# Other copiers for the gates, last attention products ahead of the turn of x1, batches 2 and 3 turned together

## The chip, the cores and the metric

One Trainium2 chip, eight cores; each core computes 4 of the 32 batches and exchanges nothing with the others. The metric is the device time of the slowest core in microseconds. Five engines run their own instruction streams and wait for each other through semaphores: TensorE (PE, with its weight loads, PEld), VectorE (DVE), ScalarE (ACT), GpSimd (POOL) and SyncE (SP), which here only starts transfers.

## What is computed

A gated cross-attention block and a gated mixture of experts, in float32:

```python
x = x + tanh(g_xattn) * xattn(layernorm(x), ctx)      # x: 32 x 100 x 128, 16 heads of 8, causal
x = x + tanh(g_ffn) * ffn(layernorm(x))
# xattn: softmax(q k^T / sqrt(8)) v, then @ Wo.T + bo; causal, so 100 of 1444 context rows matter
# ffn: 8 experts, hidden 256, erf gelu; all are computed for all tokens, and the two with the
#      highest logits are summed with the softmax of their logits
```

The experts and the router read the turned x1n; the residual added at the end is the turned x1.

## The kernel before

**Attention.** A unit is 8 of the 16 heads of one batch; there are 8 units, u = 0 to 7, two for each batch. For each unit TensorE makes masked scores (mask_scores, scores), VectorE takes row maxima (maximum), TensorE turns the maxima (turn_max), ScalarE negates them (copy_max), TensorE makes the turned scores (turned) and adds the offsets (add_offsets), ScalarE takes the exp of 100 x 800 scores (exp_scores, L665), and TensorE multiplies with the values and with ones (times_v, L424 and L428; each of its matmuls is 32 columns of weights wide, and four in a row go to four groups of 32 rows). VectorE divides by the sums (reciprocals, L807; normalise, L813: two instructions, since the sums lie in other rows than the products), TensorE projects (project_out), VectorE adds the residual (residual, L821) and takes mean and variance (stats_x1, moments_x1), GpSimd takes the power -1/2 (layer_rstd, L241), and GpSimd (batches 0, 1; L299) or VectorE (batches 2, 3; norm2) makes x1n.

**The turn of x1** (turn_x1, L445) goes by groups: X1_GROUPS are batches 0 and 1, batch 2, batch 3. ScalarE evacuates x1T_hi rounded (round_x1, L682), VectorE the remainder x1T_lo (rest_x1, L840), ScalarE the turned x1 into acc (copy_x1, L686). All large products of the experts are three products of rounded parts: hi x hi, lo x hi, hi x lo. The weights' hi part is made by ScalarE (round_weights, L639), the lo part by GpSimd (weights_lo, L290), both within the attention.

**Experts.** hidden_of(e) makes the hidden layer of expert e in two banks (add_hidden, L522), 3 x 2 products. For the first three experts (EARLY) the products on batches 0 and 1, on batch 2 and on batch 3 are made apart, as the groups come. ScalarE makes gelu twice (h_hi rounded, L729; hidden, L735), VectorE the remainder h_lo (rest_hidden, L844, L939), TensorE down(e) (L555). The gate of an expert is spread over 128 rows by a product (spread_gate, L573) into one bank, GB, and copied from there: gates 0, 2, 4, 6 by ScalarE (L742) between its two gelus, gates 1, 3, 5, 7 by VectorE (copy_gate, L947). The next spread waits for the copy before. VectorE multiplies (gate_out, L957), GpSimd adds the first six to acc (L311), VectorE the seventh (L983) and the last, in halves, into y (L962). SyncE stores y in halves.

TensorE's order in this stretch is, for e = 1 to 4: hidden_of(e + 3), spread_gate(2e - 2), down(e), spread_gate(2e - 1). The order on every engine is written out by hand. The printed functions have the profile's line numbers.

Of the kernel before, what the change touches and what calls it, by code (L numbers as in the profile page):

```python
# [32 lines left out]
TB = TH + TQ  # L33
# [16 lines left out]
GATED = 3  # L50
HIDS, HALVES, ADDS = 3, 4, E - 2
# [3 lines left out]
def build(nc, x_tok, ctx_t, w_kq, w_small, w_exp, y_out):  # L55
    with ExitStack() as stack:  # L56
# [81 lines left out]
        acc = sb("acc", [128, T])  # L138
        y = sb("y", [128, T])

        def head_values(b, h):

            at = VZ + QW * (b * HEADS + h) - h % PLACES * HD
            return vals[:, at:at + QW]

        def head_ones(h):

            at = VZ - h % PLACES * HD
            return ones[:, at:at + QW]
# [10 lines left out]
        X1_GROUPS, X1B, X1_AT = ((0, 2), (2, 3), (3, 4)), (1, 6, 7), 256  # L160
# [9 lines left out]
        ld_small = sem("ld_small")  # L170
        ld_kq, c_kq = [sem("ld_k"), sem("ld_q")], sem("c_kq")
# [19 lines left out]
        c_one_row, c_gates = sem("c_one_row"), sem("c_gates")  # L191
        b_ps, b_done = sem("b_ps"), sem("b_done")
        f_h, f_hi, f_gelu, f_lo, f_down = sem("f_h"), sem("f_hi"), sem("f_gelu"), sem("f_lo"), sem("f_down")
        f_gated, f_acc, f_y, st_y = sem("f_gated"), sem("f_acc"), sem("f_y"), sem("st_y")
# [36 lines left out]
        def _(pool):  # L231
# [73 lines left out]
            for e in range(ADDS):  # L305
                pool.wait_ge(f_gated, e + 1)
                if e == 0:
                    pool.wait_ge(acc_done, 3)
                else:
                    pool.wait_ge(f_acc, e)  # L310
                pool.tensor_tensor(out=acc[:, :], in0=acc[:, :], in1=gated[:, e % GATED, :], op=ALU.add).then_inc(f_acc, 1)  # L311

        @block.tensor
        def _(pe):
# [83 lines left out]
            def add_offsets(u):  # L398
# [8 lines left out]
                mm.then_inc(s_turned, 1)  # L407

            def times_v(u):
# [11 lines left out]
                for n in range(PLACES):  # L421
                    for j in range(2):
                        at = (2 * i + j) * QW
                        pe.matmul(ps[at:at + QW, OB[b], 0:TQ], head_values(b, (2 * i + j) * PLACES + n),  # L424
                                  probs[:, u % 2, j * PLACES + n, :], start=(n == 0), stop=(n == PLACES - 1))
                    for j in range(2):
                        at = (2 * (1 - i) + j) * QW
                        mm = pe.matmul(ps[at:at + QW, OB[b], SUMS_AT:SUMS_AT + TQ], head_ones(n),  # L428
                                       probs[:, u % 2, j * PLACES + n, :], start=(n == 0), stop=(n == PLACES - 1))
                mm.then_inc(s_out, 1)  # L430

            def project_out(b):
                pe.wait_ge(s_norm, 2 * (b + 1))
                pe.matmul(ps[0:TQ, OB[b], PROJ_AT:PROJ_AT + D], attn_t[:, b, :], wo, start=True, stop=True)\
                  .then_inc(o_ps, 1)
# [60 lines left out]
            for u in range(1, UNITS):  # L496
# [29 lines left out]
            def hidden_of(e):  # L526
# [4 lines left out]
                t0 = TB if e < EARLY else 0  # L531
                add_hidden(e, (0, 1), t0, T)
                if e == 0:
                    pe.wait_ge(x1T_l, 3)
                add_hidden(e, (2,), t0, T).then_inc(f_h, 1)

            def down(e):
# [7 lines left out]
                else:  # L545
                    pe.wait_ge(f_gelu, SPLIT + AHEAD)
# [31 lines left out]
            add_hidden(0, (0, 1), 0, TH)  # L578
            add_hidden(1, (0, 1), 0, TH)
# [15 lines left out]
            logits(0)  # L595
            logits(1)
            logits(NB - 2)
            pe.wait_ge(x1T_r, 3)
            add_hidden(0, (0, 1), TB, T)
            logits(NB - 1)  # L600
            add_hidden(0, (2,), TB, T).then_inc(f_h, 1)
            for e in range(1, AHEAD):
                hidden_of(e)
            for e in range(E):
                if e + AHEAD < E:
                    hidden_of(e + AHEAD)
# [5 lines left out]
                if 1 <= e <= E // 2:  # L612
                    spread_gate(2 * e - 1)

        @block.scalar
        def _(act):
# [50 lines left out]


# [23 lines left out]
            for u in range(UNITS):  # L692
                exp_scores(u)
                if u < 2:
                    round_kq(6 + u)
                if u + 1 < UNITS:
                    copy_max(u + 1)
                if u == 0:
                    copy_v(0)
                    copy_v(1)  # L700
                if 1 <= u <= E // 2:
                    round_weights(2 * u - 2)
                    round_weights(2 * u - 1)

# [9 lines left out]
            act.activation(spare[:, :], mv2[:, 0, 0:1], ACT.Gelu).then_inc(c_spare, 1)  # L714
            gelu_first(0)
            round_x1(1)
            gelu_first(1)
            copy_x1(1)
            round_x1(2)
            copy_x1(2)  # L720

            def gelu(e):
# [7 lines left out]
                if e > AHEAD:  # L730
                    copy_gate(2 * (e - AHEAD) - 2)
# [12 lines left out]
            for e in range(E):  # L744
                gelu(e)

        @block.vector
        def _(dve):
# [60 lines left out]
            def normalise(b):  # L809
                dve.wait_ge(s_recip, b + 1)  # L810
                for i in range(2):
                    row, other = i * 2 * QW, (1 - i) * 2 * QW
                    dve.tensor_tensor(out=attn_t[row:row + 2 * QW, b, :], in0=ps[row:row + 2 * QW, OB[b], 0:TQ],  # L813
                                      in1=recip[other:other + 2 * QW, b % 2, :], op=ALU.mult).then_inc(s_norm, 1)
# [134 lines left out]
            def gate_out(e):  # L949

                dve.wait_ge(b_done, e + 1)
                if e >= GATED:
                    dve.wait_ge(f_acc, e - GATED + 1)
                for i, (t0, t1) in enumerate(((0, T),) if e < E - 1 else ((0, TH), (TH, T))):
# [4 lines left out]
                    if e == E - 1:  # L959
                        dve.wait_ge(f_acc, e)  # L960
                        dve.wait_ge(f_gated, e + 1 + i)
                        dve.tensor_tensor(out=y[:, t0:t1], in0=acc[:, t0:t1], in1=gated[:, e % GATED, t0:t1],  # L962
                                          op=ALU.add).then_inc(f_y, 1)

# [14 lines left out]
            for e in range(E // 2, ADDS + 1):  # L979
                gate_out(e)  # L980
            dve.wait_ge(f_gated, ADDS + 1)
            dve.wait_ge(f_acc, ADDS)
            dve.tensor_tensor(out=acc[:, :], in0=acc[:, :], in1=gated[:, ADDS % GATED, :], op=ALU.add).then_inc(f_acc, 1)  # L983
# [35 lines left out]
```

## Time and profile before

| | |
|---|---|
| three runs | 70.37, 70.70, 72.52 us; median 70.7 |
| the profiled execution | 70.44 us; spans of the cores 67.5 to 68.7 us |
| the profiled core (core 1) | span 68.7 us, granted TensorE clock 0.978 |
| busy, share of the span | PE 85%, DVE 69%, PEld 68%, ACT 53%, POOL 51% |
| chain that ended last, by engine | PE 45%, POOL 20%, DVE 8%, DMA 8%, ACT 7%, issue 4% |

The span is from the first to the last instruction; the time of the execution has 1.7 us more around it. The chain follows what released what, back from the last instruction; its shares say which engine the end waited for, not which was busy. All rows are from the profiled core.

### The profile page before, as it was taken

How to read it: one execution, taken by the hardware profiler on the slowest of the kernel's cores; microseconds unless marked ns; L12 is line 12 of the kernel's file. 1: busy time of each engine (PE TensorE's matmuls, PEld its weight loads, DVE VectorE, ACT ScalarE, POOL GpSimd, SP SyncE). 2: the span in 40 equal slices, each digit the busy share in tenths (PEclk: the TensorE clock that was granted, in tenths of full speed). 3: DMA queues.
4: the chain of work that ended last, by engine and by line, in shares of the span. 5: the costliest groups of instructions: out<-in, count | busy, mean ns of one | idle time of the engine just before them, and what ended most of it. 6: DMA issues, size and time to landing. Idle time of an engine off the chain costs nothing.

```text
span 68.7 us, 1771 instructions; the slowest of 8 cores (67.5 to 68.7 us)
## 1 busy us (share of the span) xinstructions
PE 58.2 (85%) x701; PEld 46.6 (68%) x701; DVE 47.4 (69%) x119; ACT 36.6 (53%) x74; POOL 34.9 (51%) x56
## 2 busy tenths in 40 slices
PE   3997199999999999999599799999999999967100
PEld 1354097686876787688388698999797977747000
DVE  2997169581753998996668941898884946897460
ACT  0730846354559998935339902799849568300000
POOL 5935998086004999999930320410018458367500
PEclk9999999999999999999999999999999999999965
DMA  0789999300000000000000000000000000000012
GB/s 0 204 115 281 312 220 387 136 0 10 0 0 0 10 0 0 10 5 0 14 0 0 0 0 0 10 5 0 0 0 0 0 0 0 0 0 0 0 49 70
DMA packets 1812, 3.15 MB, mean 46 GB/s; under 512 B 196, under 2 KB 1292, under 8 KB 1804
## 3 DMA queue, kind: packets, MB, share of 16 engines
q1 hardware_dynamic: 1372, 2.81, 14.1%
q10 hardware_dynamic: 432, 0.23, 1.2%
q8 instruction: 5, 0.08, 0.5%
q14 instruction: 3, 0.02, 0.1%
HBM read 2.84 MB, written 0.20 MB: 44 GB/s over the span
## 4 chain that ended last, share of the span: by engine, by line
PE 45%; POOL 20%; DVE 8%; DMA 8%; ACT 7%; issue 4%; ACTq 2%; POOLq 2%; DVEq 0%
PE ps L522 17%; POOL w_lo L290 14%; DMA wkq_in<-w_kq 8%; PE ps L321 6%; PE ps L555 5%; PE ps L573 3%; PE ps L360 3%; DVE gated L957 3%; ACT h_hi L729 2%; POOL x1n L299 2%; ACT kq_round L630 2%; DVE h_lo L939 2%; PE ps L355 2%; POOL rstd L241 2%; POOLq L56 2%
## 5 line engine op out<-in xcount | busy, mean ns | idle before, releaser
L311 POOL TENSOR_TENSOR acc<-acc,gated 128x400 f32<-128x400 f32 x6 | 8.6, 1429 | 10.9 <-DVE gated L957 10.7
L290 POOL TENSOR_TENSOR w_lo<-wraw,w_hi 128x512 fp32r<-128x512 f32 x8 | 9.9, 1276 | 4.9 <-ACT w_hi L639 4.9
L801 DVE TENSOR_REDUCE row_max<-ps 100x8 bf16<-100x800 f32 x8 | 7.9, 991 | 3.6 <-PE ps L360 3.4
L665 ACT ACTIVATE probs<-ps 100x800 f32<-100x800 f32 x8 | 6.6, 829 | 2.9 <-PE ps L405 2.9
L729 ACT ACTIVATE h_hi<-ps 128x800 fp32r<-128x800 f32 (+1 forms) x8 | 6.2, 770 | 3.7 <-PE ps L522 3.7
L844 DVE TENSOR_TENSOR h_lo<-hidden,h_hi 128x800 fp32r<-128x800 f32 (+1 forms) x9 | 7.1, 796 | 0.0
L424 PE MATMUL ps<-probs,vals 128*32 128x100 f32 x128 | 7.1, 252 | 0.0
L428 PE MATMUL ps<-probs,ones 128*32 128x100 f32 x128 | 7.0, 251 | 0.0
L241 POOL TENSOR_TENSOR rstd<-var_eps,minus_half 100x1 f32<-100x1 f32 (+1 forms) x6 | 4.1, 683 | 5.3 <-DVE var_eps L758 5.2
L522 PE MATMUL ps<-x1T_hi,w_hi 128*128 128x100 f32 (+2 forms) x28 | 6.5, 313 | 0.4 <-DVE x1T_lo L840 0.4
L630 ACT ACTIVATE kq_round<-ps 128x400 fp32r<-128x400 f32 x8 | 4.0, 502 | 4.0 <-PE ps L321 4.0
L522 PE MATMUL ps<-x1T_hi,w_lo 128*128 128x100 f32 (+2 forms) x28 | 6.1, 300 | 0.0
L522 PE MATMUL ps<-x1T_lo,w_hi 128*128 128x100 f32 (+2 forms) x28 | 6.0, 301 | 0.0
L424 PEld LDWEIGHTS ps<-probs,vals 128*32 128x32 f32 x128 | 5.3, 109 | 0.4 <-issue 0.2
L555 PE MATMUL ps<-h_hi,w_hi 128*128 128x400 f32 (+1 forms) x18 | 4.6, 336 | 1.1 <-DVE gated L957 1.0
L735 ACT ACTIVATE hidden<-ps 128x800 f32<-128x800 f32 (+1 forms) x7 | 5.4, 767 | 0.0
L360 PEld LDWEIGHTS ps<-k_rows,q_rows 32*100 32x100 f32 x64 | 3.4, 161 | 2.8 <-issue 2.0
L428 PEld LDWEIGHTS ps<-probs,ones 128*32 128x32 f32 x128 | 5.3, 109 | 0.0
L462 PE MATMUL ps<-zeros 128*128 128x512 bf16 x11 | 4.2, 535 | 1.2 <-DVE zeros L776 1.2
L522 PEld LDWEIGHTS ps<-x1T_hi,w_hi 128*128 128x128 f32 x28 | 4.4, 190 | 0.7 <-DVE x1T_lo L840 0.5
L321 PE MATMUL ps<-xT,wkq 128*128 128x200 f32 x16 | 3.5, 350 | 1.5 <-ACT xT L634 1.5
L522 PEld LDWEIGHTS ps<-x1T_hi,w_lo 128*128 128x128 f32 x28 | 4.6, 191 | 0.0
(117 smaller groups left out, 144.9 us busy)
## 6 DMA issues: line engine op xcount, KB each, us to landing
wraw<-w_exp SPq DMA_DIRECT2D x4, 512.0 KB, 8.4
xin<-x_tok SPq DMA_DIRECT2D x2, 100.0 KB
y_out<-y SPq DMA_DIRECT2D x2, 100.0 KB, 1.7
small<-w_small SPq DMA_DIRECT2D x1, 197.0 KB, 5.6
wkq_in<-w_kq ACTq DMA_DIRECT2D x2, 64.0 KB, 4.2
cT<-ctx_t ACTq DMA_DIRECT2D x1, 100.0 KB, 3.2
cT<-ctx_t SPq DMA_DIRECT2D x1, 100.0 KB, 5.3
```

The lines of the kernel that those rows point to most:

```text
L241: pool.tensor_tensor(out=rs[:, b0:b1], in0=var[:, b0:b1], in1=minus_half[:, 0:b1 - b0], op=ALU.pow).then_inc(s_rstd, 1)
L290: pool.tensor_tensor(out=w_lo[:, e, :], in0=wraw[:, e, :], in1=w_hi[:, e, :].bitcast(F32), op=ALU.subtract).then_inc(w_l, 1)
L311: pool.tensor_tensor(out=acc[:, :], in0=acc[:, :], in1=gated[:, e % GATED, :], op=ALU.add).then_inc(f_acc, 1)
L321: mm = pe.matmul(out, wkq[:, which, 2 * pair + i, :], src[:, half * TH:(half + 1) * TH].rearrange("c (b t) -> c b t", b=HB2), start=True, ...
L424: pe.matmul(ps[at:at + QW, OB[b], 0:TQ], head_values(b, (2 * i + j) * PLACES + n), probs[:, u % 2, j * PLACES + n, :], start=(n == 0), sto ...
L428: mm = pe.matmul(ps[at:at + QW, OB[b], SUMS_AT:SUMS_AT + TQ], head_ones(n), probs[:, u % 2, j * PLACES + n, :], start=(n == 0), stop=(n == ...
L522: mm = pe.matmul(ps[:, HB[e] + f, t0:t1], w[:, e, f * 128:(f + 1) * 128], h[:, t0:t1], start=(i == 0), stop=(i == 2))
L555: mm = pe.matmul(ps[:, bank, t0:t1], w[:, e, FF + f * D:FF + (f + 1) * D], h[:, e % HALVES, f, t0:t1], start=(f == 0 and i == 0), stop=(f ...
L665: act.activation(probs[0:TQ, u % 2, :, :].rearrange("k (j s) q -> k j (s q)", j=2), ps[0:TQ, STB[u % 2]:STB[u % 2] + 2, 0:T], ACT.Exp, sca ...
L729: act.activation(h_hi[:, e % HALVES, :, t0:T], src, ACT.Gelu).then_inc(f_hi, 1)
L801: dve.tensor_reduce(row_max[:, u % 2, :].rearrange("q (j s) -> q j s", j=2), ps[0:TQ, SB:SB + 2, 0:T].rearrange("q j (s k) -> q j s k", k=TQ),
L844: dve.tensor_tensor(out=h_lo[:, e % HALVES, :, t0:t1], in0=hidden[:, e % HIDS, :, t0:t1], in1=h_hi[:, e % HALVES, :, t0:t1].bitcast(F32), ...
```

## The change

- **Weights:** ScalarE's rounding of the experts' weights begins behind the exp of unit 0 and is spread over units 0 to 4.
- **Values:** the products of all heads of a batch are summed into four groups of 32 rows over both of its units, with the heads in another order (Wo's rows are permuted on the way in), so that sums and products lie in the same rows and one normalise does. The loop runs over halves of a unit.
- **End of attention:** the last exp is made in two halves; the last times_v goes ahead of turn_x1(0); the Gelu table is loaded right behind the last exp. VectorE does reciprocals and normalise of batch 3 ahead of rest_x1(0). project_out(3) stands between the products of experts 0 and 1. GpSimd makes x1n of batch 2 too.
- **Batches 2, 3** are one group, turned into bank 7. logits(0) and logits(1) stand ahead of that turn.
- **Gates:** ScalarE copies gates 1, 3, 5 ahead of its gelus of experts 5, 6, 7, and gate 7 behind all. VectorE copies gates 0, 2, 4, 6. TensorE's order in that stretch stays as it is, written otherwise.
- **Sums:** GpSimd adds the first three products to acc; VectorE sums the others into a new tile `late`, with GATED at 5.

The core of the diff:

```diff
-                for n in range(PLACES):
-                    for j in range(2):
-                        at = (2 * i + j) * QW
-                        pe.matmul(ps[at:at + QW, OB[b], 0:TQ], head_values(b, (2 * i + j) * PLACES + n),
-                                  probs[:, u % 2, j * PLACES + n, :], start=(n == 0), stop=(n == PLACES - 1))
-                    for j in range(2):
-                        at = (2 * (1 - i) + j) * QW
-                        mm = pe.matmul(ps[at:at + QW, OB[b], SUMS_AT:SUMS_AT + TQ], head_ones(n),
-                                       probs[:, u % 2, j * PLACES + n, :], start=(n == 0), stop=(n == PLACES - 1))
+                for j in range(2):
+                    if u == UNITS - 1 and j == 1:
+                        pe.wait_ge(s_probs, UNITS + 1)
+                    for n in range(PLACES):
+                        pe.matmul(ps[n * QW:(n + 1) * QW, OB[b], 0:TQ], head_values(b, (2 * i + j) * PLACES + n),
+                                  probs[:, u % 2, j * PLACES + n, :], start=(i == 0 and j == 0),
+                                  stop=(i == 1 and j == 1), skip_group_check=True)
+                    for n in range(PLACES):
+                        mm = pe.matmul(ps[n * QW:(n + 1) * QW, OB[b], SUMS_AT:SUMS_AT + TQ],
+                                       head_ones((2 * i + j) * PLACES + n), probs[:, u % 2, j * PLACES + n, :],
+                                       start=False, stop=(i == 1 and j == 1), skip_group_check=True)
...
+            times_v(UNITS - 1)
             turn_x1(0)
-            times_v(UNITS - 1)
...
             add_hidden(0, (0, 1), 0, TH)
+            project_out(NB - 1)
             add_hidden(1, (0, 1), 0, TH)
             pe.wait_ge(x1T_l, 1)
             for e in range(SPLIT):
                 add_hidden(e, (2,), 0, TH).then_inc(f_h, 1)
-            project_out(NB - 1)
-            turn_x1(1)
             pe.wait_ge(acc_done, 1)
             add_hidden(2, (0, 1, 2), 0, TH)
-            pe.wait_ge(x1T_l, 2)
-            add_hidden(2, (0, 1, 2), TH, TB)
-            for e in range(SPLIT):
-                pe.wait_ge(f_gelu, e + 1)
-                add_hidden(e, (0, 1, 2), TH, TB)
-            pe.wait_ge(x1_done, NB)
-            keep_warm(BEHIND, X1B[2])
-            turn_x1(2)
             logits(0)
             logits(1)
+            pe.wait_ge(x1_done, NB)
+            keep_warm(BEHIND, X1B[1])
+            turn_x1(1)
+            pe.wait_ge(x1T_r, 2)
+            add_hidden(0, (0, 1), TH, T)
             logits(NB - 2)
...
+            for u in range(UNITS - 1):
                 exp_scores(u)
+                if u == 0:
+                    round_weights(0)
+                if u == 1:
+                    round_weights(2)
                 if u < 2:
                     round_kq(6 + u)
+                copy_max(u + 1)
                 if u == 0:
+                    round_weights(1)
                     copy_v(0)
                     copy_v(1)
...
+            exp_last()
+            act.activation(spare[:, :], mv2[:, 0, 0:1], ACT.Gelu).then_inc(c_spare, 1)
...
             for e in range(E):
+                if e > AHEAD + 1:
+                    copy_gate(2 * (e - AHEAD) - 3)
                 gelu(e)
+                if e == 0:
+                    copy_x1(1)
+            copy_gate(E - 1)
...
-            rest_x1(0)
             reciprocals(NB - 1)
             normalise(NB - 1)
-            norm2(NB - 2)
+            rest_x1(0)
             residual(NB - 1)
             stats_x1(NB - 1)
             moments_x1(NB - 1)
+            norm2(NB - 1)
+            rest_first(0)
             rest_x1(1)
-            rest_first(0)
-            norm2(NB - 1)
             rest_first(1)
-            rest_x1(2)
...
             for e in range(E // 2):
-                copy_gate(2 * e + 1)
+                copy_gate(2 * e)
                 gate_out(e)
                 rest_hidden(e + E // 2)
...
+            gate_out(4)
+            dve.wait_ge(f_gated, 5)
+            add_late(0, gated[:, 3, :], gated[:, 4, :])
+            gate_out(5)
+            dve.wait_ge(f_gated, 6)
+            add_late(1, late[:, :], gated[:, 5 % GATED, :])
             dve.wait_ge(f_acc, ADDS)
+            add_late(2, late[:, :], acc[:, :])
+            gate_out(6)
+            dve.wait_ge(f_gated, 7)
+            add_late(3, late[:, :], gated[:, 6 % GATED, :])
             gate_out(E - 1)
```

## Rows read from the trace of the kernel before

**Rows 1.** Page, costliest groups: count | busy us, mean ns | idle before, releaser

```profile
L290 POOL TENSOR_TENSOR w_lo<-wraw,w_hi 128x512 fp32r<-128x512 f32 x8 | 9.9, 1276 | 4.9 <-ACT w_hi L639 4.9
```

**Rows 2.** Chain that ended last: start us, us, what

```profile
21.50 9.91 POOL w_lo L290 x8
...
34.33 0.56 PE ps L445 x4
...
35.72 1.52 PE ps L522 x12
...
39.02 2.21 PE ps L522 x18
```

**Rows 3.** Timeline of ScalarE in the first units: start us, us, instruction

```profile
16.07 0.50 ACT L630 ACTIVATE kq_round<-ps 128x400 fp32r<-128x400 f32 x1 [0.52 <-PE ps L321]
...
20.81 1.13 ACT L639 ACTIVATE w_hi<-wraw 128x512 fp32r<-128x512 f32 x2
```

**Rows 4.** Timeline from the end of attention to the first experts

```profile
32.37 0.84 ACT L665 ACTIVATE probs<-ps 100x800 f32<-100x800 f32 x1 [0.81 <-PE ps L405]
...
32.76 0.55 DVE L813 TENSOR_TENSOR attn_t<-ps,recip 64x100 f32<-64x100 f32 x2
...
33.87 0.35 DVE L821 SCALAR_TENSOR_TENSOR x<-ps,gates_t,xb 100x128 f32<-100x128 f32 x1 [0.56 <-PE ps L434]
...
34.93 0.34 ACT L682 ACTIVATE x1T_hi<-ps 128x200 fp32r<-128x200 f32 x1 [1.72 <-PE ps L445]
...
35.03 0.56 POOL L241 TENSOR_TENSOR rstd<-var_eps,minus_half 100x1 f32<-100x1 f32 x1 [0.76 <-DVE var_eps L758]
...
35.79 0.78 DVE L807 RECIPROCAL recip<-ps 128x100 f32<-128x100 f32 x1
...
36.06 1.28 ACT L714 ACT_TABLE_LOAD   x1
...
37.35 0.20 ACT L714 ACTIVATE spare<-mv 100x1 f32<-100x1 f32 x1
```

**Rows 5.** Timeline, batches 2 and 3, up to the first full-width product

```profile
38.87 0.98 POOL L241 TENSOR_TENSOR rstd<-var_eps,minus_half 100x1 f32<-100x1 f32 x1 [3.28 <-DVE var_eps L758]
...
42.20 0.42 PE L522 MATMUL ps<-x1T_hi,w_hi 128*128 128x100 f32 x2
...
44.42 0.59 PE L522 MATMUL ps<-x1T_hi,w_hi 128*128 128x400 f32 x2
```

**Rows 6.** Timeline of the experts' stretch

```profile
47.71 1.87 DVE L844 TENSOR_TENSOR h_lo<-hidden,h_hi 128x800 fp32r<-128x800 f32 x2
...
53.95 0.98 DVE L844 TENSOR_TENSOR h_lo<-hidden,h_hi 128x800 fp32r<-128x800 f32 x1
...
54.07 0.84 ACT L729 ACTIVATE h_hi<-ps 128x800 fp32r<-128x800 f32 x1 [0.90 <-PE ps L522]
...
54.11 1.73 POOL L311 TENSOR_TENSOR acc<-acc,gated 128x400 f32<-128x400 f32 x1 [1.14 <-DVE gated L957]
...
55.35 0.18 PEld L573 LDWEIGHTS ps<-gT,one_row 128*128 128x128 f32 x1 [0.38 <-ACT gate_all L742]
...
55.46 0.37 PEld L522 LDWEIGHTS ps<-x1T_hi,w_hi 128*128 128x128 f32 x2
...
55.84 0.57 DVE L947 COPY gate_all<-ps 128x400 f32<-128x400 f32 x1 [0.91 <-PE ps L573]
```

**Rows 7.** Timeline of VectorE and GpSimd at the end

```profile
59.67 1.91 DVE L939 TENSOR_TENSOR h_lo<-hidden,h_hi 128x400 fp32r<-128x400 f32 x2
...
62.15 2.23 POOL L311 TENSOR_TENSOR acc<-acc,gated 128x400 f32<-128x400 f32 x2 [1.00 <-DVE gated L957]
...
64.48 0.58 DVE L983 TENSOR_TENSOR acc<-acc,gated 128x400 f32<-128x400 f32 x1 [1.45 <-POOL acc L311]
...
64.98 0.36 DVE L957 TENSOR_TENSOR gated<-ps,gate_all 128x200 f32<-128x200 f32 x1
...
66.19 0.37 DVE L962 TENSOR_TENSOR y<-acc,gated 128x200 f32<-128x200 f32 x1
```

More of the change, by code:

```diff
@@ L32 @@
 TH = HB2 * TQ
-TB = TH + TQ
 QUADS = 4
@@ L49 @@
 AHEAD = 3
-GATED = 3
-HIDS, HALVES, ADDS = 3, 4, E - 2
+GATED = 5
+HIDS, HALVES, ADDS = 3, 4, 3
 DOWNS = 3
@@ L138, in build @@
         acc = sb("acc", [128, T])
+        late = sb("late", [128, T])
         y = sb("y", [128, T])
         def head_values(b, h):
-            at = VZ + QW * (b * HEADS + h) - h % PLACES * HD
+            at = VZ + QW * (b * HEADS + h) - h // PLACES * HD
             return vals[:, at:at + QW]
         def head_ones(h):
-            at = VZ - h % PLACES * HD
+            at = VZ - h // PLACES * HD
             return ones[:, at:at + QW]
@@ L666, in exp_scores, with exp_last @@
                                ps[0:TQ, STB[u % 2]:STB[u % 2] + 2, 0:T], ACT.Exp, scale=SCALE).then_inc(s_probs, 1)
+            def exp_last():
+                act.wait_ge(s_out, UNITS - 2)
+                for j in range(2):
+                    act.wait_ge(s_turned, UNITS + j)
+                    act.activation(probs[0:TQ, 1, j * PLACES:(j + 1) * PLACES, :].rearrange("k s q -> k (s q)"),
+                                   ps[0:TQ, STB[1] + j, 0:T], ACT.Exp, scale=SCALE).then_inc(s_probs, 1)
             expand_kq(0)
@@ L690, in _ @@
             act.activation(rT[:, 0:E], router, ACT.Copy).then_inc(rt_hi, 1)
-            for u in range(UNITS):
+            for u in range(UNITS - 1):
                 exp_scores(u)
+                if u == 0:
+                    round_weights(0)
+                if u == 1:
+                    round_weights(2)
                 if u < 2:
                     round_kq(6 + u)
-                if u + 1 < UNITS:
-                    copy_max(u + 1)
+                copy_max(u + 1)
                 if u == 0:
+                    round_weights(1)
                     copy_v(0)
                     copy_v(1)
-                if 1 <= u <= E // 2:
-                    round_weights(2 * u - 2)
+                if u == 2 or u == 3:
                     round_weights(2 * u - 1)
+                    round_weights(2 * u)
+                if u == 4:
+                    round_weights(E - 1)
+            exp_last()
+            act.activation(spare[:, :], mv2[:, 0, 0:1], ACT.Gelu).then_inc(c_spare, 1)
             def gelu_first(e):
@@ L713, in _ @@
             copy_x1(0)
-            act.activation(spare[:, :], mv2[:, 0, 0:1], ACT.Gelu).then_inc(c_spare, 1)
             gelu_first(0)
+            gelu_first(1)
             round_x1(1)
[L717 to L720, printed above, removed]
             def gelu(e):
@@ L810, in normalise @@
                 dve.wait_ge(s_recip, b + 1)
[L811 to L814, printed above, removed]
+                dve.tensor_tensor(out=attn_t[:, b, :], in0=ps[:, OB[b], 0:TQ], in1=recip[:, b % 2, :],
+                                  op=ALU.mult).then_inc(s_norm, 1)
             def residual(b):
@@ L951, in gate_out @@
                 dve.wait_ge(b_done, e + 1)
-                if e >= GATED:
-                    dve.wait_ge(f_acc, e - GATED + 1)
+                if e == GATED:
+                    dve.wait_ge(f_acc, 1)
+                if e == GATED + 1:
+                    dve.wait_ge(f_acc, 2)
+                if e == GATED + 2:
+                    dve.wait_ge(f_acc, 3)
                 for i, (t0, t1) in enumerate(((0, T),) if e < E - 1 else ((0, TH), (TH, T))):
@@ L959, in gate_out, with add_late @@
                     if e == E - 1:
-                        dve.wait_ge(f_acc, e)
+                        dve.wait_ge(f_late, E - ADDS - 1)
                         dve.wait_ge(f_gated, e + 1 + i)
-                        dve.tensor_tensor(out=y[:, t0:t1], in0=acc[:, t0:t1], in1=gated[:, e % GATED, t0:t1],
+                        dve.tensor_tensor(out=y[:, t0:t1], in0=late[:, t0:t1], in1=gated[:, e % GATED, t0:t1],
                                           op=ALU.add).then_inc(f_y, 1)
+            def add_late(n, one, other):
+                if n:
+                    dve.wait_ge(f_late, n)
+                dve.tensor_tensor(out=late[:, :], in0=one, in1=other, op=ALU.add).then_inc(f_late, 1)
             routing = route()
```

46 lines of the change are left out of this document (19 added, 27 removed).

## The prediction, made before the changed kernel ran

> **What bounds the kernel now.** I read the page's groups first, then the chain that ended last, then the timeline around each place that the diff touches. Three things are to be seen. First, GpSimd's eight weight remainders (w_lo) run back to back for 9.9 us after GpSimd has stood idle for 4.9 us [rows 1]; the chain passes through them, through the rstd and x1n that GpSimd makes behind them, and so into the first turn of x1 at 34.33 [rows 2]. The products of the last unit with the values stand behind that turn in TensorE's order. Second, between 39.02 and 41.07 TensorE runs 18 products on batch 2 alone, which are on the chain [rows 2] (its row holds the last one's latency too). One of them takes 0.11 us with its 100 columns; from 35.72 on twelve with 200 columns take about as long each, 0.11 to 0.13 [rows 2]: the columns cost nothing at this width. Third, in the experts' stretch TensorE waits four times about 0.38 us for ScalarE's copy of a gate, of which one row stands; VectorE idles 0.91 us in the same period of 2.87 us [rows 6]. Behind it the end hangs on GpSimd's sums and on VectorE [rows 7].
>
> **Part 1: weights earlier.** ScalarE's first weight copies go into its idle time: the first behind the first exp, into the 0.52 us that ScalarE now idles ahead of the kq_round at 16.07 [rows 3]. The third goes behind the second exp, before a like wait. I cost both at nothing; uncovered they are 0.52 us each [rows 3]. GpSimd is free from 21.50 - 4.9 = 16.6 [rows 1, 2], so the remainders begin at 16.6. They then follow ScalarE's copies, of which the last comes at 27.8 behind the fifth exp; counting on at 1.24 us each GpSimd ends at about 29.6, not 31.4. Then x1n of batch 1 is ready at 32.8 in place of 34.3. The gain in the unit loop itself is nothing, since TensorE has no gap there.
>
> **Part 2: end of attention.** One normalising product of 128 rows replaces two of 64; the pair took 0.55 us [rows 4]. The trace has no such instruction of 128 rows; it lies between 0.28 (half of the pair) and 0.35 (x1 on 128 columns at 33.87 [rows 4]), and I take 0.28, since its columns are the pair's: normalise of batch 2 ends at 33.05, not 33.31, and the projection starts at 33.10. The last unit's products follow at 33.30. They need the split exp: 32.07 to 32.96 in two instructions against 32.37 to 33.21 in one [rows 4], so both halves are there. The products take 0.83 us (from the turn's end at 34.89 to 35.72 [rows 2]), to 34.13; the turn of batches 0 and 1 starts there, 0.2 us earlier than at 34.33. Its evacuation starts 0.60 us after it (34.33 to 34.93 [rows 2, 4]), takes 0.34 [rows 4], and the first expert products start at 34.13 + 0.60 + 0.34 + 0.1 = 35.17, against 35.72 [rows 2]. TensorE now stands idle for 0.4 us in that place, because the products that hid the evacuation have gone ahead; this is in the sum.
>
> The Gelu table load (1.28 us at 36.06 [rows 4]) moves ahead of that evacuation: 32.96 to 34.25, then the small Gelu, free at 34.4, before ScalarE is wanted at 34.73. It used to lie on the way to the first gelu. In the rows no idle time stands ahead of the load, and the small Gelu begins at 37.35, so nothing beside 1.28 us is lost [rows 4]. The Trainium skill, in "ScalarE: Activation LUTs", section "What ACT_TABLE_LOAD costs", adds a drain of about 1.38 us to each switch, 2.66 us in all, which the trace doesn't show; what such a drain would do is rival (b).
>
> **Part 3: batch 3's own path.** The changed order of VectorE is residual and moments of batch 2 (33.60 to 34.68, by the same steps that began at 33.87 [rows 4]), then recip 34.65, 0.78 us [rows 4], then one normalise, to 35.72; only then the remainder of x1T, to 36.03. TensorE puts the projection of batch 3 between two experts' products at 35.78. x1 of batch 3 starts at 36.28. From x1's start to rstd's start it is 1.16 us (33.87 to 35.03 [rows 4]), and rstd takes 0.56 there; it took 0.98 at 38.87 beside VectorE's h_lo [rows 4, 5], which is now queued behind norm2, so 0.56. GpSimd first makes x1n of batch 2 (0.8 us, done at 36.2, before the 37.44 at which it is needed). x1n of batch 3 ends at 38.39, the turn of both batches starts at 38.43. TensorE meanwhile has the products of the three experts on batches 0, 1, logits 0 and 1 (now ahead) and the two warming matmuls, to 38.35: no loss. The evacuation starts 0.60 later, 39.03, takes 0.34, and the first products on batches 2, 3 start at 39.43, in place of 42.20 for batch 3 alone [rows 5]. From 42.20 to the first full-width product at 44.42 [rows 5] it took 2.22; two more logits add 0.18. So that product starts at 41.83: **2.6 us earlier**. The 18 products are gone and nothing replaces them, since they ride in the others' columns. The copy of x1's second half (0.34 us) now sits in ScalarE between two gelus; ScalarE has about 0.1 us of slack before TensorE needs its result at the fourth expert, so that copy is free if the slack holds, at most 0.3 if not.
>
> **Part 4: gates and sums.** TensorE's order is unchanged: spread, hidden, spread, down. Only the copiers swap. I write times on the clock of before; 2.6 comes off each. The copy of gate 0 is now VectorE's, and stands behind its two h_lo of 47.71, which end at 49.58 [rows 6]. It ends at 50.07, and the spread of gate 1, in which TensorE was kept until 49.62, waits until 50.12: **0.5 later** in this first period. Then the swap works. Without waits TensorE's period is 2.57 (six pairs at 0.37 us and two spreads at 0.18 us [rows 6]). A copy starts 0.49 us after its spread's load that stood free (55.35 to 55.84), I take 0.56 behind other products, and takes 0.57 [rows 6]; down takes 1.1, so the copy ends 0.1 before the odd spread needs the bank. What is late next is VectorE: its h_lo of an expert must wait for ScalarE's second gelu, which, with 0.84 us for the first [rows 6] and as much for the second, ends about 2.0 after the even spread's load, and GpSimd's sum comes in between. At 53.95 VectorE's h_lo had begun when GpSimd's sum was asked for at 54.11, and that sum took 1.73 in place of the 1.1 of one of the two at 62.15 [rows 6, 7]; at 59.67 two h_lo of 400 took 1.91 us with a sum beside them [rows 7]. So the two exclude each other. Going on by these durations, h_lo of expert 5 (wanted at 53.34) stands behind the second sum until 54.05 and ends at 54.88; the copy of gate 4 is then 0.34 late, TensorE loses 0.23. At expert 6, h_lo (55.90) and the third sum (55.93) come at the same moment. If VectorE is first, down of expert 5 starts at 58.1 (58.33 before); if GpSimd is first, h_lo ends 0.95 later and the end moves by 0.46. So of the 4 x 0.38 = 1.5 us that TensorE waited only some 0.2 come back.
>
> The tail does better. Behind the h_lo of expert 7 (58.25 to 59.29, no sum beside it), VectorE runs the product of expert 4 at 59.22, then four late sums of 0.58 us with a wait of 0.1 ahead of each [rows 7], two products at 0.48 between them, then the four last steps of before (64.98 to 66.19 + 0.37, 1.58 us). That is 0.56 + 4 x 0.67 + 2 x 0.48 - 0.08 + 1.58 = 5.7, to 64.95. Before, it was 66.56: **1.6 us earlier**, or 1.15 if GpSimd wins above. TensorE's last down is done at 61.6 and isn't in the way.
>
> Sum: 2.6 + 1.6 = 4.2 us, or 3.75. The profiled execution took 70.44 us for a span of 68.7, and the 2.1 us of the output transfer stay. So 66.2 or 66.7. The shown runs' median, 70.7, lies 0.26 above the profiled time, and the lowest 0.07 below; I take 66.4.
>
> **Rivals.**
> (a) Batch 3 gives less: its path has no slack from the projection to the turn, and each step adds. If recip ahead of the x1T remainder delays the products, if normalise is dearer, or if ScalarE's slack of 0.1 us is gone, 0.8 to 1.8 us are lost, near 67.5. Against: all of its steps have rows. 0.12.
> (b) The table switch holds ScalarE longer behind the exp than its own 1.28 us. If it took twice its row, 2.57 us, ScalarE would come free at 35.7, not 34.4, the evacuation wanted at 34.73 would be 0.95 late, and batch 3's products, with 0.1 of slack, as late: 67.2. Against: the row at 36.06, with nothing before and the small Gelu right behind. 0.03. This is what the section on ACT_TABLE_LOAD of the Trainium skill's "ScalarE: Activation LUTs" would give.
> (c) The swap gives all it says: VectorE is in time from the first gate on. Then four times 0.3 us come back in place of 0.2 in all, and the tail follows: 65.3. For it: VectorE's 0.91 us of idleness. Against: the two h_lo at 47.71 stand ahead of the first copy in its order. 0.10.
> (d) GpSimd's sums go first every time, and h_lo of experts 4, 5 and 6 each stand behind one, for 0.3 to 0.5 us of TensorE each: 67.2. 0.10. "SBUF — State Buffer" of the Trainium skill, section "Who interferes with whom", says that the first to issue holds the shared ports for its whole instruction; the trace agrees (1.73 against 1.1 us).
> (e) Slower: the products with the values lose their overlap. Now all units add into the same four groups of 32 rows, where each unit had its own. A unit takes 0.83 us while four groups run at once. If consecutive products had to wait for each other, each at 0.11 us, the pace of the 18 in rows 2, the 32 instructions of a unit would take 3.5 us, 2.7 more in each of eight units, and TensorE has no gap there: 66.4 + 21 = 87. From 0.5 us a unit on it turns the sign. Against: four products in a row still go to four different groups, before and after. 0.03.
> (f) No effect beyond 2%: (a), (b) and (d) meet in full, 69.5. 0.03.
>
> **The numbers.** The forecast, with both outcomes at expert 6, 66.0 to 66.9, has 0.59. The range takes in (b), (c), (d) and most of (a): 65.3 to 67.7. A measurement of this kernel tells 2%, 1.4 us, from no change. Faster: 0.94; same 0.03; slower 0.03.
>
> **What would show it.** The first products on x1T at about 35.1; the table load ahead of the turn; the first full-width hidden product near 41.8; a wait of 0.9 at the spread of gate 1 behind VectorE; small waits later; three sums on GpSimd of which at least one delays an h_lo; VectorE without a gap from about 56.6 to the end; a span near 64.6. I'd be wrong if the unit loop's period rose above the present 2.1 to 2.3 us, if the Gelu load held up ScalarE, or if the turn of batches 2 and 3 came after 39.

## The result, and the profile after the change

The changed kernel took 67.39 us (median of 4 runs, 66.40 to 68.38), the kernel before on the same chip 71.61 us (4 runs, 70.37 to 72.73). The ratio is 0.943 (95% interval 0.937 to 0.949): faster. In a second comparison it took 66.37 us against 71.02 us, ratio 0.943 (0.936 to 0.950). The forecast was 66.4 us.

In some executions a core runs longer at a lower granted clock, as core 5 did in the profiled one of the changed kernel (span 66.6 us, clock 0.957); the medians hold such executions, the ratios leave them out, and none is given where only one execution is left. Core 1 is shown from here on (span 64.3 us, against 68.7 us before).

A finer yardstick is used below: the time **from the start of the first exp of the scores to the end of the last y**, read in the trace of each run's profiled execution on all eight cores, whose median stands here. All eight cores of one execution agree within 0.1 us in it, and two executions of the changed kernel both give 47.51 us. Before it is 51.85 us (14.71 to 66.56 on core 1), now 47.51 us: **4.34 us less**, where the prediction's sum said 4.2. It is cut at VectorE's first reading of the logits (lg), which falls from 28.31 to 25.70 us behind the first exp: 2.61 us come from ahead of that point and 1.73 us from behind it. The two marks in the timelines of core 1, before and after:

```profile
14.71 0.84 ACT L665 ACTIVATE probs<-ps 100x800 f32<-100x800 f32 x1 [0.71 <-PE ps L405]
...
43.02 0.23 DVE L900 TENSOR_REDUCE lg<-ps 100x32 f32<-100x64 f32 x1 [0.58 <-PE ps L455]
```

```profile
14.65 0.84 ACT L660 ACTIVATE probs<-ps 100x800 f32<-100x800 f32 x1 [0.70 <-PE ps L405]
...
40.35 0.23 DVE L906 TENSOR_REDUCE lg<-ps 100x32 f32<-100x64 f32 x1 [0.18 <-PE ps L458]
```

The group of the weight remainders, which answers [rows 1] (count | busy us, mean ns | idle before, releaser), and the first weight copy in the timeline of ScalarE, ahead of the kq_round of [rows 3]:

```profile
L290 POOL TENSOR_TENSOR w_lo<-wraw,w_hi 128x512 fp32r<-128x512 f32 x8 | 10.1, 1275 | 3.0 <-ACT w_hi L634 2.9
```

```profile
15.39 0.62 ACT L634 ACTIVATE w_hi<-wraw 128x512 fp32r<-128x512 f32 x1
16.01 0.50 ACT L625 ACTIVATE kq_round<-ps 128x400 fp32r<-128x400 f32 x1
```

ScalarE now makes that copy where it idled 0.52 us before. The remainders are as long as before, but begin at 16.47 and end at 29.52, where they ended at 31.41 [rows 2].

The timeline from the end of attention to the first full-width product, which answers [rows 4, 5]:

```profile
32.03 0.80 POOL L299 TENSOR_SCALAR x1n<-x,mv,rstd 100x128 f32<-100x128 f32 x1
32.19 0.90 ACT L668 ACTIVATE probs<-ps 100x400 f32<-100x400 f32 x2 [0.69 <-PE ps L405]
...
32.71 0.26 DVE L821 TENSOR_TENSOR attn_t<-ps,recip 128x100 f32<-128x100 f32 x1
...
33.10 1.28 ACT L714 ACT_TABLE_LOAD   x1
33.42 0.16 PEld L426 LDWEIGHTS ps<-probs,vals 128*32 128x32 f32 x8
...
34.24 0.20 PEld L448 LDWEIGHTS ps<-ident,x1n 100*128 100x128 f32 x2 [0.15 <-issue]
...
34.40 0.20 ACT L714 ACTIVATE spare<-mv 100x1 f32<-100x1 f32 x1
...
34.53 0.77 DVE L817 RECIPROCAL recip<-ps 128x100 f32<-128x100 f32 x1
...
34.84 0.34 ACT L685 ACTIVATE x1T_hi<-ps 128x200 fp32r<-128x200 f32 x1 [0.24 <-PE ps L448]
35.23 0.30 PEld L525 LDWEIGHTS ps<-x1T_hi,w_hi 128*128 128x128 f32 x2 [0.62 <-ACT x1T_hi L685]
...
35.34 0.26 DVE L821 TENSOR_TENSOR attn_t<-ps,recip 128x100 f32<-128x100 f32 x1
...
36.19 0.35 DVE L829 SCALAR_TENSOR_TENSOR x<-ps,gates_t,xb 100x128 f32<-100x128 f32 x1 [0.32 <-PE ps L437]
...
37.36 0.56 POOL L241 TENSOR_TENSOR rstd<-var_eps,minus_half 100x1 f32<-100x1 f32 x1 [1.20 <-DVE var_eps L768]
...
38.35 0.20 PEld L448 LDWEIGHTS ps<-ident,x1n 100*128 100x128 f32 x2 [0.41 <-DVE x1n L771]
...
39.34 0.30 PEld L525 LDWEIGHTS ps<-x1T_hi,w_hi 128*128 128x128 f32 x2 [0.62 <-ACT x1T_hi L685]
...
41.80 0.55 PE L525 MATMUL ps<-x1T_hi,w_hi 128*128 128x400 f32 x2
```

The last unit's products (33.42) stand ahead of the turn (34.24). The table load and its small Gelu are over before x1T can be evacuated. The second turn comes at 38.35, and the first full-width product at 41.80 instead of 44.42 [rows 5].

The timeline of the experts' stretch, which answers [rows 6]:

```profile
45.05 1.87 DVE L852 TENSOR_TENSOR h_lo<-hidden,h_hi 128x800 fp32r<-128x800 f32 x2
...
46.85 0.56 DVE L953 COPY gate_all<-ps 128x400 f32<-128x400 f32 x1
...
47.46 0.18 PEld L574 LDWEIGHTS ps<-gT,one_row 128*128 128x128 f32 x1 [0.87 <-DVE gate_all L953]
...
47.93 0.98 DVE L852 TENSOR_TENSOR h_lo<-hidden,h_hi 128x800 fp32r<-128x800 f32 x1
...
48.09 1.73 POOL L311 TENSOR_TENSOR acc<-acc,gated 128x400 f32<-128x400 f32 x1 [5.81 <-DVE gated L967]
...
50.36 1.05 POOL L311 TENSOR_TENSOR acc<-acc,gated 128x400 f32<-128x400 f32 x1 [0.54 <-DVE gated L967]
...
50.64 1.62 DVE L852 TENSOR_TENSOR h_lo<-hidden,h_hi 128x800 fp32r<-128x800 f32 x1 [0.36 <-ACT hidden L740]
...
52.79 0.18 PEld L574 LDWEIGHTS ps<-gT,one_row 128*128 128x128 f32 x1 [0.28 <-DVE gate_all L953]
...
53.20 0.99 DVE L852 TENSOR_TENSOR h_lo<-hidden,h_hi 128x800 fp32r<-128x800 f32 x1
...
53.30 1.80 POOL L311 TENSOR_TENSOR acc<-acc,gated 128x400 f32<-128x400 f32 x1 [1.89 <-DVE gated L967]
```

Read the durations of h_lo and of the sum in pairs. Whoever starts first has its usual 0.98 or 1.05 us; whoever starts second has 1.73, 1.80 or 1.62 us. At expert 5 the sum is first, and the delayed h_lo makes TensorE wait 0.28 us at the spread of gate 5. The wait of 0.87 us stands where the copy of gate 0 lies behind two h_lo.

The end of the chain of waits (start us, us, what), which answers [rows 7]:

```profile
55.65 0.43 DVE h_lo L945
...
56.71 0.50 DVE gated L967
...
58.33 0.59 DVE late L978
...
61.80 0.37 DVE y L972
```

In the chain the last 6.5 us are VectorE's alone. GpSimd's sums, which stood in it before (those at 62.15 [rows 7]), aren't in it.

### The profile page after: what moved, and what is told of

Its sections match the earlier page's. It is cut to its first block, busy times and chain, and to the rows that moved or that the text cites. A ratio compares the mean times of both kernels' runs of the same rounds, so it can differ in the third digit from the quotient of the medians.

```text
span 66.6 us, 1728 instructions; the slowest of 8 cores (63.0 to 66.6 us)
## 1 busy us (share of the span) xinstructions
PE 57.2 (86%) x683; PEld 47.2 (71%) x683; DVE 47.3 (71%) x116; ACT 37.1 (56%) x73; POOL 31.4 (47%) x54
## 4 chain that ended last, share of the span: by engine, by line
PE 66%; DVE 11%; DMA 9%; ACT 5%; issue 3%; ACTq 1%; DVEq 0%
PE ps L525 14%; PE ps L321 10%; DMA wkq_in<-w_kq 9%; PE ps L360 6%; PE ps L405 5%; PE ps L556 5%; PE ps L426 5%; PE ps L355 4%; PE ps L430 4%; DVE gated L967 3%; DVE h_lo L852 3%; PE ps L365 2%; PE ps L437 2%; PE ps L574 2%; PE ps L395 2%
## 5 line engine op out<-in xcount | busy, mean ns | idle before, releaser
L311 POOL TENSOR_TENSOR acc<-acc,gated 128x400 f32<-128x400 f32 x3 | 4.6, 1527 | 8.2 <-DVE gated L967 8.2
L525 PE MATMUL ps<-x1T_hi,w_hi 128*128 128x200 f32 (+1 forms) x22 | 5.3, 321 | 0.9 <-ACT x1T_hi L685 0.9
L430 PE MATMUL ps<-probs,ones 128*32 128x100 f32 x128 | 5.6, 249 | 0.0
L780 DVE SCALAR_TENSOR_TENSOR k_rows<-kq_round,lo_rows,ps 128x400 fp32r<-128x400 f32 x4 | 2.4, 628 | 3.8 <-ACT kq_round L625 3.8
L525 PE MATMUL ps<-x1T_hi,w_lo 128*128 128x200 f32 (+1 forms) x22 | 5.0, 307 | 0.0
L321 PEld LDWEIGHTS ps<-xT,wkq 128*128 128x128 f32 x16 | 3.3, 230 | 2.2 <-ACT wkq L619 2.1
L525 PE MATMUL ps<-x1T_lo,w_hi 128*128 128x200 f32 (+1 forms) x22 | 4.9, 310 | 0.0
L321 PE MATMUL ps<-cT,wkq 128*128 128x200 f32 x16 | 4.8, 440 | 0.0
L634 ACT ACTIVATE w_hi<-wraw 128x512 fp32r<-128x512 f32 x8 | 4.8, 617 | 0.0
L967 DVE TENSOR_TENSOR gated<-ps,gate_all 128x400 f32<-128x400 f32 (+1 forms) x9 | 4.7, 519 | 0.0
```

The source lines that it names most:

```text
L321: mm = pe.matmul(out, wkq[:, which, 2 * pair + i, :], src[:, half * TH:(half + 1) * TH].rearrange("c (b t) -> c b t", b=HB2), start=True, ...
L430: mm = pe.matmul(ps[n * QW:(n + 1) * QW, OB[b], SUMS_AT:SUMS_AT + TQ], head_ones((2 * i + j) * PLACES + n), probs[:, u % 2, j * PLACES + n ...
L525: mm = pe.matmul(ps[:, HB[e] + f, t0:t1], w[:, e, f * 128:(f + 1) * 128], h[:, t0:t1], start=(i == 0), stop=(i == 2))
L967: dve.tensor_tensor(out=gated[:, e % GATED, t0:t1], in0=ps[:, bank, t0:t1], in1=gate_all[:, e, t0:t1], op=ALU.mult).then_inc(f_gated, 1)
```

## The experiments

Each was compared with the kernel before; ratios are to it, with their 95% intervals. The differences in the yardstick are against the changed kernel's 47.51 us. By the ratios alone only four kernels stand apart from the changed one's 0.937 to 0.949: the swap undone, both edits at the end of attention undone, and the last two. The smaller differences rest on the yardstick, with one profiled execution of each kernel.

**The changed kernel again.**

> The changed kernel, unaltered, as the measure for the others of this series. Theory: 66.4 to 66.7 us, a ratio of 0.943 to before; TensorE waits 0.87 at the spread of gate 1 and 0.28 at that of gate 5, and h_lo of expert 6 goes ahead of GpSimd's third sum on every core, since ScalarE's gelu is done 0.1 us before the sum is asked for. Rival: the order at expert 6 is a toss, and on some core the third sum goes first; that core then ends 0.45 us later.

66.37 us, and 47.51 us in the yardstick. On every core h_lo of expert 6 started about 0.1 us ahead of the third sum, in this run and in the one above. In 16 meetings out of 16 VectorE was first, so nothing speaks for a toss, and the case in which GpSimd wins there did not occur.

**The swap of the copiers undone.**

```
 ScalarE:  act.activation(h_hi...)
+          if e > AHEAD: copy_gate(2 * (e - AHEAD) - 2)
-          if e > AHEAD + 1: copy_gate(2 * (e - AHEAD) - 3)
-          copy_gate(E - 1)
 VectorE: -copy_gate(2 * e)
          +copy_gate(2 * e + 1)
```

> The changed kernel with the copiers as before: ScalarE copies gates 0, 2, 4, 6 between its gelus, VectorE 1, 3, 5, 7. Theory, from rows of both traces: TensorE's rhythm of 2.87 us is back with four waits of 0.38, but its last spread comes only 0.3 us later, since the first wait shrinks from 0.87; VectorE's last copy, however, is gate 7's, behind that last spread, instead of gate 6's, so its two last h_lo end 1.3 us later and the end with them: plus 1.3 us, 67.8. Rival A: the swap only matters for TensorE's waits: plus 0.3 us. Rival B: the swap gives back all four waits: plus 1.2 to 1.5 with TensorE itself that much later.

68.07 us, ratio 0.967 (0.958 to 0.977); yardstick 48.88, **1.37 more**. The timeline of its core 1, whose first exp starts at 13.91 (that of the changed kernel at 14.65):

```profile
54.80 0.18 PEld L574 LDWEIGHTS ps<-gT,one_row 128*128 128x128 f32 x1 [0.37 <-ACT gate_all L749]
...
55.28 0.58 DVE L952 COPY gate_all<-ps 128x400 f32<-128x400 f32 x1 [0.91 <-PE ps L574]
...
56.26 1.05 DVE L944 TENSOR_TENSOR h_lo<-hidden,h_hi 128x400 fp32r<-128x400 f32 x2
```

Counted from the first exp, TensorE reaches the spread of gate 7 at 40.89 here and at 40.63 with the swap: 0.26 us, all that TensorE gains by the swap. VectorE, however, reaches h_lo of expert 7 at 42.35 against 41.00. Without the swap its last copy is gate 7's, which must wait for that last spread, and a product and h_lo stand behind it. With the swap its last copy is gate 6's. That is where 1.1 of the 1.37 us are.

**The sums undone**: six on GpSimd and one late, as before.

```
-GATED, ADDS = 5, 3
+GATED, ADDS = 3, E - 2
-VectorE: four late sums
+VectorE: one sum into acc
```

> The changed kernel with the sums as before: GpSimd adds six products, VectorE the seventh, three buffers. Theory: GpSimd's fourth sum holds up the second half of expert 7's h_lo by 0.85 us, as before; behind that the end takes 5.05 us from the product of expert 4, against 5.5 with the late sums: plus 0.35 us, 66.9. Rival: GpSimd's sums were the bound of the end, and without the late sums the end is 1 us later or more.

67.05 us, ratio 0.947 (0.938 to 0.956); yardstick 47.88, 0.37 more. The timeline of its core 1, whose first exp starts at 14.54:

```profile
55.52 1.92 DVE L945 TENSOR_TENSOR h_lo<-hidden,h_hi 128x400 fp32r<-128x400 f32 x2
```

GpSimd's fourth sum (from 55.58) makes the h_lo of expert 7 last 1.92 us, where it takes 1.06 in the changed kernel. Behind it the end takes 4.96 us with the sums undone and 5.46 with the late sums. So the late sums cost VectorE 0.5 us, and what they win is that no sum of GpSimd meets the last h_lo. With the 1.37 us of the swap the 0.37 us are 1.74 us, as much as the 1.73 us gained behind lg; the two were not undone together.

**Turn and last products in the old order; weights at the old times; both.**

```
+            turn_x1(0)
             times_v(UNITS - 1)
-            turn_x1(0)
```

```
-                if u == 0: round_weights(0)
-                if u == 1: round_weights(2)
-                (1 behind unit 0; 3 to 6 behind units 2, 3; 7 behind 4)
+                if 1 <= u <= E // 2:
+                    round_weights(2 * u - 2)
+                    round_weights(2 * u - 1)
```

> The changed kernel with the turn of batches 0 and 1 ahead of the last unit's products. Theory: x1n of both is ready by 32.8, so the turn starts without a wait, 0.6 us long; it delays the products by 0.6, but VectorE is busy with batch 2 until 0.3 us after they would have ended, so batch 3's path moves by 0.2 us: plus 0.2. TensorE's 0.4 us of idleness behind the turn is gone and shows up later as a longer wait for x1n of batch 3. Rival: the order is worth the whole 0.6 us of the turn.

> The changed kernel with ScalarE's weight rounding where it was, in units 1 to 4. Theory: GpSimd's remainders end at 31.4 again and x1n of batch 1 at 34.25, but the turn stands behind the last products and starts at 34.24 in any case: 0 to plus 0.1 us. Rival: the weights are what the attention's end waited for, and the turn and all behind it come 1 us later.

> Both undone: the weights late, and the turn ahead of the last products. Theory: the last products wait behind a turn that waits for x1n until 34.3; the reciprocal of batch 3 starts at 35.7 in place of 34.5, and batch 3's path and the end are 1.2 us later: 67.7. So the two edits are two ways out of one wait, and do not add. Rival: the effects add, plus 0.2 to 0.3 us.

The order alone: 66.50 us, ratio 0.942 (0.932 to 0.952), yardstick +0.18. The weights alone: 67.04 us, 0.944 (0.937 to 0.952), +0.05. Both: 67.49 us, 0.956 (0.950 to 0.961), yardstick 48.69, **+1.18**, five times the sum of the two. With both undone the reciprocal of batch 3 starts 21.08 us behind the first exp, as in the kernel before; with either one kept at 19.88 to 20.08. In the trace with both undone the wait is back at the turn:

```profile
34.45 0.20 PEld L448 LDWEIGHTS ps<-ident,x1n 100*128 100x128 f32 x2 [1.00 <-POOL x1n L299]
```

So the products of the last unit were held behind an x1n that came late from GpSimd. To make x1n early and to take the products out from behind it are two ways out of one wait, and either is enough.

**The merged batches alone**, in the kernel before.

```
-X1_GROUPS = ((0, 2), (2, 3), (3, 4))
+X1_GROUPS = ((0, 2), (2, 4))
-18 products on batch 2 alone, turn_x1(2)
```

With the merge VectorE's norm2(3) goes ahead of rest_first(0), and ScalarE's gelu_first(1) ahead of round_x1(1).

> The kernel before with nothing changed but that batches 2 and 3 are turned together. Theory: the 18 products on batch 2 alone are gone; x1n of batch 3 is ready at 39.8 (rstd 0.56, no h_lo beside it), the turn starts there and not at 41.3, the first full-width product at 43.3 and not at 44.4: minus 1.15 us, 69.3, ratio 0.984. Rival A: the merge alone gives the whole 2.6 us of the stretch, ratio 0.963. Rival B: waiting for batch 3 costs batch 2's head start and it gives nothing.

71.57 us (69.95 to 71.95), without a ratio, so that its time alone shows nothing. The yardstick is 50.72, 1.13 below before's 51.85, and lg 1.15 earlier. The 2.6 us of Part 3 are not the merge's alone. The timelines of its core 1:

```profile
15.05 0.84 ACT L656 ACTIVATE probs<-ps 100x800 f32<-100x800 f32 x1 [0.70 <-PE ps L404]
```

```profile
36.14 0.78 DVE L796 RECIPROCAL recip<-ps 128x100 f32<-128x100 f32 x1
...
36.95 0.55 DVE L802 TENSOR_TENSOR attn_t<-ps,recip 64x100 f32<-64x100 f32 x2
...
38.06 0.35 DVE L810 SCALAR_TENSOR_TENSOR x<-ps,gates_t,xb 100x128 f32<-100x128 f32 x1 [0.17 <-PE ps L433]
...
42.21 0.23 DVE L888 TENSOR_REDUCE lg<-ps 100x32 f32<-100x64 f32 x1 [0.18 <-PE ps L454]
```

**One sum waits for h_lo.** The second sum, which delays h_lo of expert 5, is held back.

```
+                if e == 1: pool.wait_ge(f_lo, SPLIT + 6)
```

> The changed kernel, with GpSimd's second sum made to wait until h_lo of expert 5 is done. Theory (GpSimd's sum and VectorE's subtraction of two tiles in SBUF exclude each other): h_lo of expert 5 takes 0.98 us, not 1.62, TensorE's wait of 0.28 us at the spread of gate 5 goes, the end comes 0.28 us earlier: minus 0.28. Rival: h_lo of expert 5 is long for another reason and stays at 1.6 us: no change.

66.34 us, ratio 0.940 (0.934 to 0.947); yardstick 47.63, **0.12 more**. The expectation was missed. Timeline of core 3:

```profile
50.53 0.99 DVE L854 TENSOR_TENSOR h_lo<-hidden,h_hi 128x800 fp32r<-128x800 f32 x1 [0.36 <-ACT hidden L742]
...
51.69 2.25 POOL L313 TENSOR_TENSOR acc<-acc,gated 128x400 f32<-128x400 f32 x2 [1.98 <-DVE h_lo L854]
...
53.07 1.72 DVE L854 TENSOR_TENSOR h_lo<-hidden,h_hi 128x800 fp32r<-128x800 f32 x1 [0.36 <-ACT hidden L742]
...
55.33 0.18 PEld L576 LDWEIGHTS ps<-gT,one_row 128*128 128x128 f32 x1 [0.40 <-DVE gate_all L955]
```

h_lo of expert 5 is whole again, and the wait of 0.28 us is gone. But GpSimd, now late, ran the third sum right behind the second (2.25 us for two) and into h_lo of expert 6. The collision moved by one expert and cost 0.40 in place of 0.28 us: the 0.12 us.

**Both sums wait**: the second and the third.

```
+                if e in (1, 2): pool.wait_ge(f_lo, SPLIT + e + 5)
```

> The changed kernel, with GpSimd's second sum waiting for h_lo of expert 5 and its third for h_lo of expert 6. The run with the second alone made to wait lost at expert 6 what it won at expert 5 (h_lo 1.72 us behind the third sum, a wait of 0.40 at the spread of gate 7). Theory: both h_lo take 0.99 us, only the wait of 0.87 at the spread of gate 1 is left, and from the first exp to the last y it takes 47.15 us in place of 47.51. Rival: VectorE's work sets the pace whatever the order, and it stays at 47.5 or above.

66.61 us, ratio 0.940 (0.935 to 0.945); yardstick 47.29, 0.22 less, where 0.36 were expected. Both h_lo take 0.99 us, and of TensorE's waits for a gate only the first (0.86 us) is left. That the length of h_lo is due to the sum beside it is shown by this. TensorE reaches its last spread 0.24 us earlier, not 0.36: the 0.28 us came back but for 0.04, and the theory had asked for more than that wait.

**Gate 0 copied between the two h_lo.**

```
 rest_hidden(2)
+copy_gate(0)
 rest_hidden(3)
```

> The changed kernel, with VectorE copying gate 0 ahead of expert 3's h_lo and not behind it. Theory: TensorE's wait of 0.87 us at the spread of gate 1 goes; the next odd spread may wait 0.25; h_lo of expert 5 is now ahead of GpSimd's second sum, so the wait of 0.28 goes too; TensorE is 0.9 us earlier at the last spread, and VectorE's tail with it: minus 0.9, 65.6. Rival: VectorE's work is the bound in this stretch, and the time comes back as gaps: minus 0.3 at most.

66.04 us, ratio 0.936 (0.928 to 0.943); yardstick 46.87, 0.64 less, where 0.9 were expected. On core 1:

```profile
48.12 0.18 PEld L574 LDWEIGHTS ps<-gT,one_row 128*128 128x128 f32 x1 [0.19 <-DVE gate_all L953]
...
51.02 1.07 POOL L311 TENSOR_TENSOR acc<-acc,gated 128x400 f32<-128x400 f32 x1 [0.49 <-DVE gated L967]
...
51.30 1.64 DVE L852 TENSOR_TENSOR h_lo<-hidden,h_hi 128x800 fp32r<-128x800 f32 x1 [0.36 <-ACT hidden L740]
...
53.48 0.18 PEld L574 LDWEIGHTS ps<-gT,one_row 128*128 128x128 f32 x1 [0.33 <-DVE gate_all L953]
```

The waits of 0.87 and 0.28 us at the spreads of gates 1 and 5 are gone, and new ones of 0.19 and 0.33 us have come at those of gates 3 and 7: 0.63 us less, as measured. Again the collision was not removed, but came at another expert.

**A fourth sum on GpSimd**, beside the last products, on top of the previous edit.

```
-ADDS = 3
+ADDS = 4
+                if e == ADDS - 1: pool.wait_ge(f_lo, SPLIT + E + 1)
-VectorE: four late sums
+VectorE: three late sums, that of acc as the last
```

> As gate0_first, and GpSimd adds a fourth product, after the last h_lo, so that VectorE makes three late sums and not four. Theory: the fourth sum (1.05 us) runs beside VectorE's two products from PSUM and delays the first late sum by about 0.1; one late sum of 0.6 us less: minus 0.5 against gate0_first, 65.1. Rival: the sum collides with the late sums and nothing is won.

65.32 us, ratio 0.922 (0.915 to 0.928); yardstick 46.33, 0.54 below the previous kernel. The tail of core 1:

```profile
58.18 1.04 DVE L969 TENSOR_TENSOR gated<-ps,gate_all 128x400 f32<-128x400 f32 x2
58.42 1.05 POOL L313 TENSOR_TENSOR acc<-acc,gated 128x400 f32<-128x400 f32 x1 [2.95 <-DVE h_lo L947]
59.26 0.66 DVE L980 TENSOR_TENSOR late<-gated 128x400 f32<-128x400 f32 x1
```

One late sum left VectorE, and GpSimd's sum ran beside VectorE's products without making either longer. Only the late sum that met its end took 0.66 instead of 0.57 us.

**All of it**: gate 0 first, the fourth sum, and the second and third sums behind h_lo.

> Gate 0 copied first, a fourth sum on GpSimd behind the last h_lo, and the second and third sums made to wait for h_lo of experts 5 and 6. Theory: h_lo of expert 6 takes 0.99 us in place of 1.63, the wait of 0.31 us at the spread of gate 7 goes, the last h_lo waits for ScalarE's last gelu instead: 46.0 us from the first exp to the last y in place of 46.33, near 64.9 in all. Rival: the second sum, now after h_lo, pushes the third into the last h_lo, and nothing is won.

65.89 us (median of 6; 64.43 the lowest), ratio 0.915 (0.905 to 0.924); yardstick 46.06, which is 0.27 below the previous kernel and **1.45 below the changed one**. The h_lo of expert 6 takes 0.99 us, and of TensorE's waits for a gate one of 0.19 us is left. It beats both kernels of this case. From the kernel with the fourth sum the ratios don't separate it, as their intervals overlap; the yardstick does.

## Where the prediction held, and where it missed

**Weights (Part 1).** Remainders from 16.47 to 29.52 (said: 16.6 to 29.6), x1n of batch 1 ready at 32.83 (32.8). The prediction gave the weights nothing in the unit loop and used the earlier x1n only as a condition of the turn. What they are worth depends on the turn's order: with the turn behind the last products 0.05 us, with it ahead of them 1.0 us (48.69 against 47.69). The prediction never named this dependence.

**End of attention (Part 2).** Normalise took 0.26 us (0.28), the turn came at 34.24 (34.13), the first products at 35.23 (35.17). The table load ended before the evacuation was wanted.

**Batch 3 (Part 3).** x at 36.19 (36.28), rstd 0.56 us as taken, the turn at 38.35 (38.43), first full-width product 41.80 (41.83). The 2.61 us measured at lg are about 1.2 us of the earlier start of batch 3's reciprocal (21.08 to 19.88), 1.15 us of the merge, and a rest of 0.26 us. The timelines place that rest: from the start of batch 3's reciprocal to the start of its x it is 1.92 us before (35.79 to 37.71) and with the merge alone (36.14 to 38.06), and 1.66 us now (34.53 to 36.19), with a normalise of 0.26 us in it in place of 0.55.

**Gates and sums (Part 4).** The copy of gate 0 made TensorE wait 0.87 us (0.9); h_lo of expert 5 stood behind the second sum, and TensorE lost 0.28 us (0.23). Three things were off.
- The toss at expert 6 was not seen: h_lo went first on all cores.
- The step from "only some 0.2 come back" to "The tail does better" puts the gain in the wrong place. For TensorE the 0.2 held (0.26). But the swap is worth 1.37 us and the moved sums 0.37 us. The prediction had VectorE's times right: its last h_lo at 58.25, in place of 59.67, is 55.65 less 2.6 us, and 55.65 was measured. So most of the 1.6 us that it books on the tail was won before the tail began, and it didn't say that this comes from gate 7's copy leaving VectorE.
- The tail took 5.54 us from the product of expert 4 (56.63) to the end (62.17), not 5.7. The mis-sized term is the wait of 0.1 us ahead of each late sum. It is there ahead of a sum that follows a sum (58.90 to 59.00), and 0.03 to 0.04 us ahead of the three that follow a product.

**Sum.** 4.34 us against 4.2. The four parts that were undone or done alone give 1.18 + 1.13 + 1.37 + 0.37 = 4.05 us. For the other 0.29 us no run was made: by the timelines above, one normalise for two would account for most of it; the table load's place and VectorE's order are not excluded. That the parts add up is taken, not shown, and the first of them is itself a pair that doesn't. The forecast was put at 66.4, between 66.2 and 66.7, and single executions of the second comparison lie between 66.16 and 66.62: that its median, 66.37, came within 0.03 us is luck, that the sum came within 0.14 us of the yardstick is not.

**Rivals.** (a) falls: no step of batch 3's path was late, and the turn of batches 0 and 1 by 0.11 us only. (b) falls: the small Gelu begins at 34.40, 0.02 us behind the table load's 33.10 + 1.28 us, and the exp ends at 33.09. What the Trainium skill says in "ScalarE: Activation LUTs", section "What ACT_TABLE_LOAD costs", on a drain of 1.38 us beside the load, the trace doesn't bear out here. (c) was not reached, but moving the copy of gate 0 alone brought 0.64 of the 1.1 us (66.4 to 65.3) that it promised. (d) falls: of three sums one was ahead of h_lo. Its mechanism is real, and cost 0.28 us once. (e) falls: a unit's 32 products take 0.82 us (33.42 to 34.24), against 0.83 before. (f) falls: the ratio is clear of 2%.

## What to carry to other kernels

Undo the edits in pairs as well as one at a time: two that each seem worth nothing may be two ways out of the same wait. When work is dealt out between engines, count what each has to do behind the last event it waits for; here that decided more than the waits of the engine that looked like the bound. And a collision that is moved by a wait must be followed to its next meeting, for it cost 0.12 us more one expert on.

## What the runs showed of the hardware

- VectorE's subtraction of two SBUF tensors and GpSimd's sum don't share: 0.98 becomes 1.62 to 1.72 us and 1.05 becomes 1.73 to 1.80 us for the second to start, and the first keeps its time, in the cases shown above. VectorE's product with one input in PSUM isn't touched by the same sum (1.04 us for two, beside 1.05 us). "SBUF — State Buffer" of the Trainium skill, section "Who interferes with whom", says the same of one and of two SBUF inputs, and the trace agrees.
- The lead of 0.1 us at expert 6 fell to h_lo on all eight cores, in both profiled executions, and the cores of one execution agree within 0.05 us over 47.51 us: a close meeting of two engines came out alike each time.
